# Residual rows added by TensorE through the identity in the output and down projections of a Mamba pair with a gated feed-forward layer

**Trace summary.** How to read it: one execution, slowest core, us unless ns; L and a number is a source line. 1 busy time by engine, 2 the same in 40 slices (tenths; PEclk the granted TensorE clock), 3 DMA queues, 4 the chain that set the end, 5 groups by cost and what they waited for, 6 DMA issues and landing times.

```text
span 4596.7 us, 60452 instructions
## 1 busy us (share of the span) xinstructions
PE 3753.5 (82%) x14592; PEld 2079.1 (45%) x14592; DVE 4307.7 (94%) x4541; ACT 2937.7 (64%) x6242; POOL 3813.3 (83%) x2380
## 2 busy tenths in 40 slices
PE   2445888888888888988889888888888888888889
PEld 0112544445444454544445444545445454444466
DVE  2999999999999999999999999999999999999961
ACT  4656666666676676666667666667666666766531
POOL 4878888889888888988889888889888888888741
PEclk7667999999999998999999999999999999999999
DMA  3544556445455544555555455554545565454532
GB/s 121 159 143 125 164 152 177 147 125 163 139 164 160 165 142 132 154 151 166 169 151 145 138 148 155 168 166 142 145 137 162 155 173 161 127 155 134 164 98 82
DMA packets 332575, 680.81 MB, mean 148 GB/s; under 512 B 87105, under 2 KB 88385, under 8 KB 332161
## 3 DMA queue, kind: packets, MB, share of 16 engines
q1 hardware_dynamic: 332160, 676.19, 50.2%
HBM read 583.58 MB, written 92.27 MB: 147 GB/s over the span
## 4 chain that ended last, share of the span: by engine, by line
DVE 56%; issue 19%; PE 14%; ACT 4%; POOL 4%; DMA 1%; DVEq 1%; SPq 1%; ACTq 0%; POOLq 0%
DVE dA L931 27%; DVE states L941 20%; PE misc L472 11%; PE y L472 3%; DVE hid L963 2%; POOL states L817 2%; DVE misc L977 1%; DVE stats L898 1%; ACT dA L628 1%; DMA dd_scratch<-dd 1%; DVE xc L915 1%; DVE misc L970 1%; POOL tmp L829 1%; DVE xn L910 1%; DVE zs L957 1%
## 5 line engine op out<-in xcount | busy, mean ns | idle before, releaser
L817 POOL TENSOR_TENSOR states<-dd_rep,b_rep 128x1024 f32<-128x1024 f32 x1024 | 2406.4, 2362 | 374.2 <-PE y L472 280.0
L931 DVE TENSOR_TENSOR_SCAN dA<-dA,carry,states 128x512 f32<-128x512 f32 x2048 | 2586.8, 1277 | 22.7 <-ACT dA L628 15.3
L628 ACT ACTIVATE dA<-dd_rep,a_neg 128x512 f32<-128x512 f32 x2048 | 1330.2, 683 | 926.1 <-DVE states L941 889.0
L472 PE MATMUL misc<-xnT,gate_up_w 128*128 128x256 f32 x6144 | 1407.5, 387 | 9.8 <-ACT xnT L721 8.0
L472 PEld LDWEIGHTS misc<-xnT,gate_up_w 128*128 128x128 f32 x6144 | 1168.4, 193 | 389.1 <-issue 218.5
L941 DVE TENSOR_TENSOR states<-dA,c_rep 128x1024 f32<-128x1024 f32 x1024 | 1233.7, 1205 | 0.2 <-ACT carry L613 0.2
L472 PE MATMUL y<-states,fold 128*32 128x512 f32 x4096 | 653.6, 768 | 504.7 <-DVE states L941 504.5
L472 PE MATMUL misc<-down_w,hid 128*128 128x512 f32 x1536 | 687.9, 595 | 0.8 <-DVE xn L910 0.8
L472 PE MATMUL misc<-x_in,in_w 128*128 128x512 f32 x1024 | 549.7, 664 | 128.5 <-DVE xn L910 94.9
L472 PEld LDWEIGHTS y<-states,fold 128*32 128x32 f32 x4096 | 125.1, 126 | 896.5 <-DVE states L941 501.7
L472 PEld LDWEIGHTS misc<-down_w,hid 128*128 128x128 f32 x1536 | 289.6, 190 | 368.4 <-issue 351.4
(11 more groups left out here) (62 smaller groups left out, 2962.2 us busy)
## 6 DMA issues: line engine op xcount, KB each, us to landing
dd_rep<-dd_scratch SPq DMA_DIRECT2D x4096, 64.0 KB, 2.1
gate_up_w<-gu_scratch SPq DMA_DIRECT2D x384, 512.0 KB, 4.5
dd_scratch<-dd SPq DMA_DIRECT2D x128, 512.0 KB, 5.5
b_rep<-bc_scratch SPq DMA_DIRECT2D x256, 128.0 KB, 3.2
c_rep<-bc_scratch SPq DMA_DIRECT2D x256, 128.0 KB, 3.2
x_in<-xT_dram SPq DMA_DIRECT2D x32, 512.0 KB, 4.3
res<-x_dram SPq DMA_DIRECT2D x16, 1024.0 KB, 6.4
out_dram<-xn SPq DMA_DIRECT2D x32, 512.0 KB, 3.6
```

The costliest lines, as they stand in the source:

```text
L472: return nc.tensor.matmul(out_, lhsT, rhs, start=(k == 0), stop=(k == n - 1), skip_group_check=True)
L628: nc.scalar.activation(dA[:, k % 2, j, :], dd_rep[:, r, 0, :], ACT.Exp, scale=a_neg[:, hh, BLK * b + r, 2 * p + j:2 * p + j + 1]).then_inc ...
L817: nc.gpsimd.tensor_tensor(states[:, k % SLOTS, :, :], dd_rep[:, r, 1, :].unsqueeze(1).broadcast_to([P, 2, T]), b_rep[:, 2 * p:2 * p + 2, : ...
L931: last = nc.vector.tensor_tensor_scan(dA[:, k % 2, j, :], dA[:, k % 2, j, :], states[:, k % SLOTS, j, :], carry[:, hh, BLK * b + r, n1:n1 ...
```

**Old kernel.**

- median of 3 runs: 4598.42 us (4594.83 to 4605.49)
- profiled execution, its own time: 4598.51 us
- span of the profile: 4596.7 us
- VectorE (DVE) busy: 4307.7 us, 94%
- GpSimd (POOL) busy: 3813.3 us, 83%
- TensorE (PE) busy: 3753.5 us, 82%
- ScalarE (ACT) busy: 2937.7 us, 64%
- granted TensorE clock: 0.91 of full speed
- from 300 to 4300 us: DVE, POOL, PE, ACT busy: 3950.72, 3506.39, 3381.40, 2697.44 us of 4000

**Reference program.**

```python
def _mamba(x, in_w, conv_w, conv_b, xproj_w, dt_w, dt_b, A_log, Dp, out_w):
    ...   # in projection, depthwise convolution, silu, x projection, delta
    dA = jnp.exp(delta[..., None] * A)
    dBu = delta[..., None] * Bm[:, :, None, :] * xc[..., None]
    ...   # h = h * dA + dBu along the sequence, 16 states per channel
    y = jnp.swapaxes(ys, 0, 1) + xc * Dp
    y = y * jax.nn.silu(z)
    return jnp.einsum('bld,od->blo', y, out_w)

x = _layernorm(x + attn(x))          # first residual: rows of x, here "res"
x = _layernorm(x + ffn(x))           # second residual: rows of the first norm, here "xn"
# ffn: h = silu(x @ wg.T) * (x @ wu.T);  return h @ wd.T
```

**Change tried.** The output projection gets a fifth product in each group of 128 rows: the identity times the rows of `res`, which adds the residual in PSUM; this product waits for the load of `res`. The down projection gets a thirteenth: the identity times the rows of `xn`. VectorE's two kinds of addition (`residual` and `down_out`) are gone. ScalarE copies the sums out of PSUM instead: O0 and O1 in ticks 8 and 9 (VectorE added them in ticks 7 and 8), the down projections in ticks 8 and 14 (VectorE: 8 and 13). In tick 8 both copies of ScalarE stand behind `xc_tanh` and `taps`, and ahead of `exps(9)`. The first normalisation is moved back by one tick.

```diff
-NORM1_STATS, NORM1_RSTD, NORM1_APPLY = 8, 9, (11, 27)
+NORM1_STATS, NORM1_RSTD, NORM1_APPLY = 9, 10, (12, 27)
-DOWN_TICK = [(1, 8), (1, 13), (0, 8), (0, 13)]
+DOWN_TICK = [(1, 8), (1, 14), (0, 8), (0, 14)]
...
                 def project_out(j2):
                     j = job(f"O{j2}")
                     pe.wait_ge(s_gated, 4 * u)
+                    pe.wait_ge(s_res, 16 * (c if hh == 0 else c + 1))
                     for i in range(2):
                         b = 2 * j2 + i
                         for k in range(DT):
-                            last = mm(misc[:, j.bank, i * DM:(i + 1) * DM], xc[:, qf, k, b * P:(b + 1) * P],
-                                      out_w[:, qf, k, :], k, DT)
+                            mm(misc[:, j.bank, i * DM:(i + 1) * DM], xc[:, qf, k, b * P:(b + 1) * P], out_w[:, qf, k, :],
+                               k, DT + 1)
+                        last = mm(misc[:, j.bank, i * DM:(i + 1) * DM], ident[:, :], res[:, b, qf * DM:(qf + 1) * DM],
+                                  DT, DT + 1)
                     last.then_inc(s_filled[j.bank], 1)
...
                         last = mm(misc[:, j.bank, :], hid[:, f, (tb % 2) * P:(tb % 2 + 1) * P],
-                                  down_w[:, f, :], f, FT)
+                                  down_w[:, f, :], f, FT + 1)
                     if third == 2:
-                        last.then_inc(s_filled[j.bank], 1)
+                        mm(misc[:, j.bank, :], ident[:, :], xn[:, tb, :], FT, FT + 1).then_inc(s_filled[j.bank], 1)
...
+                def residual_out(j2):
+                    j = MiscJob(c, hh, f"O{j2}", CH)
+                    filled(act, j)
+                    nc.scalar.copy(res[:, 2 * j2:2 * j2 + 2, qn * DM:(qn + 1) * DM],
+                                   misc[:, j.bank, :].rearrange("p (b e) -> p b e", b=2)).then_inc(s_freed[j.bank], 1)
+
+                def down_out(tb):
+                    j = MiscJob(c, hh, f"W{tb}", CH)
+                    filled(act, j)
+                    nc.scalar.copy(xn[:, tb, :], misc[:, j.bank, :]).then_inc(s_freed[j.bank], 1)
...
+                    for j2 in range(2):
+                        if "fin" in parts and k == O_TICK[j2] + 2:
+                            residual_out(j2)
+                    for tb in range(4):
+                        if DOWN_TICK[tb] == (hh, k) and ("ffn" if tb < 2 else "tail") in parts:
+                            down_out(tb)
...
-            def down_out(c, hh, tb):
-                j = MiscJob(c, hh, f"W{tb}", CH)
-                filled(dve, j)
-                nc.vector.tensor_tensor(xn[:, tb, :], misc[:, j.bank, :], xn[:, tb, :], ALU.add).then_inc(s_freed[j.bank], 1)
-                return j
...
-                def residual(j2):
-                    j = MiscJob(c, hh, f"O{j2}", CH)
-                    filled(dve, j)
-                    cf = c - 1 if hh == 0 else c
-                    dve.wait_ge(s_res, 16 * (cf + 1))
-                    part = res[:, 2 * j2:2 * j2 + 2, qn * DM:(qn + 1) * DM]
-                    nc.vector.tensor_tensor(part, misc[:, j.bank, :].rearrange("p (b e) -> p b e", b=2), part, ALU.add
-                                            ).then_inc(s_freed[j.bank], 1)
-                    return j
...
-                    for tb in range(4):
-                        if DOWN_TICK[tb] == (hh, k) and ("ffn" if tb < 2 else "tail") in parts:
-                            last_down = down_out(c, hh, tb)
                     if "tail" in parts and k == NORM2_STATS or "ffn" in parts and hh == 1 and k == NORM2_STATS:
-                        freed(dve, last_down)
+                        first = 2 * (1 - hh)
+                        freed(dve, MiscJob(c, hh, f"W{first}", CH))
+                        freed(dve, MiscJob(c, hh, f"W{first + 1}", CH))
                         norm_stats(1, *norm2_of(c, hh))
...
-                        if k == O_TICK[0] + 1:
-                            residual(0)
-                        if k == O_TICK[1] + 1:
-                            j = residual(1)
                         if k == NORM1_STATS and hh == 0:
-                            freed(dve, j)
+                            freed(dve, MiscJob(c, hh, "O0", CH))
+                            freed(dve, MiscJob(c, hh, "O1", CH))
                             norm_stats(0, c - 1, range(TB))
```

**Forecast.** VectorE was taken to bound the steady part (busy 3951 of 4000 us). About 3.8 us lost at scan 9, less 0.4 in tick 13, left 3.4 in about 30 halves: 4598 + 102 = 4700 us, between 4625 and 4735.

**Outcome.** The edit cost 3.3% of the run time.

The changed kernel takes 4751.16 us (median of 4, 4745.07 to 4753.73) against 4596.62 us (median of 4, 4593.57 to 4605.49) measured beside it: a ratio of 1.0331, with a 95% interval of 1.0316 to 1.0345. It is 154.5 us slower. The prediction said slower, but 4700 us with at most 4735.

What follows compares the result with a forecast made beforehand.

Steps and rivals of the forecast that it cites:

- VectorE gains nothing in ticks 7 and 8: Ticks 7 and 8: without the additions between the scans of ticks 8 and 9, VectorE only comes earlier to its wait.
- the terms of tick 8: Ahead of exps(9): identity products end O1 2.7 us later, two copies of 0.58 us follow; exps(9) starts 3.9 us later.
- the statistics of the first norm move behind the wait: Half with the first norm: statistics move from tick 8 to 9, behind the wait, so it loses as much, about 3.8 us.
- the 0.4 us taken back in tick 13: Tick 13: VectorE loses an addition of about 0.6 us; ScalarE's later copy and bank release may eat most; 0.4 us gained.
- the prediction's 30 halves: Whole kernel: 3.4 us lost in each of about 30 halves, 102 us.
- The way to the faster side: TensorE and ScalarE absorb the work when idle; VectorE keeps 0.6 us of each of 128 additions: 4521 us; faster 0.11.

**Why the prediction was right in its direction and too small in its size.**

**Main cause.** The change makes the kernel 154.5 us slower (4596.62 to 4751.16 us), though VectorE, busy 99% of the steady part, is freed of 128 additions of 672 ns. The loss comes about in ScalarE's fixed order: what makes Exp (the decay tiles of the next tick) late is paid by VectorE at its scan. In tick 8 of each half ScalarE must wait for the output projection before it may overwrite its input, and the identity products make that projection end about 2.6 us later; two copies of about 0.58 us, also ahead of that tick's Exp for scan 9, come on top. The Exp starts 3.6 and 3.4 us later in the two kinds of half, and ticks 7 to 9 lose 108 us in the 28 halves of the steady part, out of 135 in all (by the starts of VectorE's scans, each kernel minus the kernel before). VectorE's waits for Exp grow from 15.3 to 201.9 us over the kernel. With the products kept and plain copies left to VectorE, at the places of its additions, the kernel was 56 us slower than the one before; with ScalarE's copies kept and the products left out, so that both residuals are missing, 73 us slower. Each is a cause, and neither is all of it. The other place is in ticks 13 to 15, with 37.8 us, and there the prediction failed.

**Right: VectorE gains nothing in ticks 7 and 8.** The prediction read that scan 9 followed its Exp by only 0.15 us in the half without the first norm, so that additions taken away ahead of it only lengthen a wait. In the changed kernel VectorE stood there 5.55 us in the half with the first norm and 5.39 in the other, on average. The prediction gave these ticks 3.8 us a half; 108.1/28 = 3.86 was measured, a closer match than its parts deserve.

**Right in sum, partly by luck: the terms of tick 8.** For the Exp of tick 9 the prediction had 2.7 us by the products and 1.16 by the copies, 3.9 in all. The runs with one of the two show 2.6 and 2.5 for the products (half with the first norm, half without), 1.0 and 0.8 for the copies, and 3.6 and 3.4 in the changed kernel. So the terms were up to 0.5 us too high. What the prediction left out made up for it: in the half with the first norm the statistics now also wait for ScalarE's copy of the second part of the output projection (0.45 us on average), and in the other half tick 9 became 0.2 us longer, with VectorE standing 0.16 us for the Exp of tick 10. That the two errors nearly cancel is luck.

**Right: the statistics of the first norm move behind the wait.** Statistics of 2.9 us that stand in tick 8 can cover ScalarE's lateness. With the products alone and the statistics left in tick 8, the half with the first norm lost only 0.21 us in ticks 7 to 9, against 2.46 in the other. With the copies alone and the statistics in tick 9 it lost 1.78 against 1.51, and in the changed kernel, with both, 4.29 against 3.62. So the cover went with the move, though no run moved the statistics alone.

**Wrong: the step that failed is the 0.4 us taken back in tick 13.** The prediction saw that ScalarE's copy of the second down projection comes one tick later and frees its bank later, and set this against the addition that VectorE no longer makes: a gain of 0.4 us a half. Measured is a loss of 37.8/28 = 1.35 us a half in ticks 13 to 15. The chain in one half with the first norm is this. The next product of the input projection wants the bank that this copy frees. TensorE stood 3.57 us for it, against 1.80 us for VectorE's addition in the same half before; after that wait the product ran at a granted clock of 0.50 and took 3.78 us in place of 1.98. The gate products behind it came late, ScalarE stood 3.94 us for the first of them ahead of its Exp for scan 16 (1.92 before), and VectorE stood 1.65 us for the gate's tanh (no wait before). In tick 14 the copy also stands ahead of an Exp, and VectorE stood 0.44 us for it. With that one copy put back into tick 13 the product waited 0.84 us, took 1.98, ticks 14 and 15 had their old lengths to within 0.1 us, and the kernel took 4732.74 us, 18 us less. The gain was only half of the 33 us expected of that move, since in tick 13 the copy delays an Exp itself: that tick grew by 0.48 and 0.71 us. So the 0.4 us is not there with the copy in either tick. How much of the loss is due to the lower clock and how much to the late bank was not isolated. In the half without the first norm the same product took 1.98 us in nine of 14 halves and 3.2 to 3.5 in five, and ticks 13 to 15 lost there too, 0.94 us.

The difference of 1.75 us a half is 49 us in 28 halves, against a miss of 51 us between 4700 and 4751. Two smaller things were not foreseen and nearly cancel: ticks 16 to 31 became 11 us shorter, and of the 154.5 us, 19 lie outside the 28 halves (11.5 by the two profiled executions) or in the spread between executions, where the prediction's 30 halves allowed 7.

**The rivals.** The way to the faster side, in which TensorE and ScalarE absorb the new work in their idle time, found no support: their idle time is real (ScalarE is busy 63%), but it lies in waits that come ahead of the new work and not where that stands. Idle time that lies ahead of the new work can be used. With the two copies of tick 8 put ahead of the wait for the output projection and nothing else changed, the kernel took 4693.71 us, 57 less than the changed one. With the later copy moved to tick 13 as well it took 4679.52, and ticks 13 to 15 lost only 2.2 us in place of 37.8. That is still 81 us above the kernel before, with the wait for the output projection at 99.9 us against 49.4.

**What stays open.** With the products alone, tick 13 of the half with the first norm became 0.83 us longer. The trace shows ScalarE standing there 1.37 us for GpSimd's convolution ahead of an Exp (0.04 before), but no run isolated it. Moving the copies of tick 8 ahead of the wait also shortened ticks 13 to 15, by 8 us; the waits of tick 13 for that convolution are gone there, which was not isolated either.

**What to carry to other kernels.**

When work leaves the busiest engine, look at what that engine waits for next: if another engine's in-order program reaches that point at the same moment, the freed time turns into a wait, and work added ahead of that point is paid, unless other work of the critical engine covers it (the products cost 2.46 us in one kind of half here, and 0.21 in the other, where the statistics covered them). An engine's idle share says little about added work; read which wait comes last ahead of the critical instruction and put the new work before that wait where its inputs allow it (the same two copies, moved across one wait, were worth 57 us here). A copy that empties a bank of PSUM has two prices, its own time and the delay of whoever is next in the bank: here TensorE stood 3.57 us (1.80 before) for a copy of 0.58.

**What the runs showed of the hardware that was not expected.**

A wait of TensorE in the middle of the kernel can cost TensorE more than its own length. In the changed kernel, windows around the two waits of one half (TensorE's granted clock is the number behind the busy times):

```profile
1800.50:1804.80 4.30, 4.29 (x20) 3.43 (x19) 3.14 (x3) 0.00 (x0) 2.54 (x2) 1.00 0.00 0
1808.40:1812.10 3.70, 3.66 (x8) 1.23 (x12) 3.00 (x3) 1.36 (x4) 2.73 (x2) 0.54 0.00 0
...
1833.40:1837.20 3.80, 3.71 (x5) 1.65 (x6) 3.36 (x4) 2.29 (x6) 3.80 (x4) 0.50 0.27 75
```

Ahead of the wait the granted clock is 1.00, the level of 2.4 GHz; after 3.65 and 3.57 us without work it is 0.54 and 0.50, so 1.2 GHz for nearly all of the window, and two products of 512 columns (four records) take 3.67 and 3.78 us in place of 1.88 to 1.98. With the copy back in tick 13 and a wait of 0.84 us, the window over the same product shows the full clock:

```profile
1829.80:1831.90 2.10, 1.98 (x4) 0.68 (x4) 1.36 (x2) 2.10 (x6) 2.10 (x2) 1.00 0.42 125
```

So in that half a wait of 3.57 us cost TensorE 1.8 us more in the product behind it (3.78 - 1.98). The length of the wait alone does not decide it: in the kernel before, the product of tick 8 in the half with the first norm came after a wait of 2.6 to 2.7 us in twelve of the steady halves, and took 3.0 to 3.8 us in eight of them and 1.98 in four. Nor does VectorE always pay: in the kernel before, ticks 7 to 9 of those twelve halves were equally long (15.3 us), whether that product ran slowly or not. In the changed kernel it did pay in the half without the first norm: ticks 7 to 9 took 15.9 to 16.0 us in the nine halves in which the same product took 2.0 to 2.4, and 16.3 to 16.8 in the five in which it took 3.1 to 3.7. The Trainium skill, page "TensorE: Matmul & The Clock Gate", section "Part 1: The HAM clock gate (the "warmup" mystery)", describes the gate as having two states, half rate when the array has been idle and full rate when it has been busy; the windows above agree, with 0.50 and 1.00.
